# VectorE clamps the recurrence's exponents with minimum operations, ScalarE keeps only the exponential

## The diff under test

ScalarE's two Relu passes, which made the negated exponents from the two differences, go, and with them its drain. VectorE waits for its differences with a drain and makes the exponents with two minimum operations of 128x1024; the signal to ScalarE moves behind them. ScalarE's exponential loses its scale of -1. The signal's count and the order of everything else stay.

```diff
-            def negative_part(q):
+            def exponentials(q):
                 act.wait_ge(s_dg, q + 1)
-                A(ee[:, 2:4, :], ee[:, 0:2, :], ACT.Relu, scale=-1.0)
-
-            def positive_part(q):
-                A(ee[:, 0:2, :], ee[:, 0:2, :], ACT.Relu)
-
-            def exponentials(q):
-                act.drain()
-                A(ee[:, :, :], ee[:, :, :], ACT.Exp, scale=-1.0).then_inc(s_e, 1)
+                A(ee[:, :, :], ee[:, :, :], ACT.Exp).then_inc(s_e, 1)
...
                                 nc.scalar.copy(Vg[:, t, :], ps[:, PJ + t, :]).then_inc(s_Ve, 1)
-                                if more and t == 0:
-                                    negative_part(4 * b + 4 + g)
-                                if more and t == 1:
-                                    positive_part(4 * b + 4 + g)
                                 if more and t == 2:
                                     exponentials(4 * b + 4 + g)
...
                 v.scalar_tensor_tensor(ee[:, 1, :], Mx[:, 0:T], td[:, c:c + 1], kvr[:, 0, :], ALU.add,
-                                       ALU.subtract).then_inc(s_dg, 1)
+                                       ALU.subtract)
+                v.drain()
+                v.tensor_scalar(ee[:, 2:4, :], ee[:, 0:2, :], 0.0, None, ALU.min)
+                v.tensor_scalar(ee[:, 0:2, :], ee[:, 0:2, :], -1.0, 0.0, ALU.mult, ALU.min).then_inc(s_dg, 1)
```

More of the change, by code:

```diff
@@ L738, in _ @@
                 if j in EXPS_AT:
[L739 to L742, removed]
+                    exponentials(EXPS_AT.index(j))
                 if j == 39:
```

## The computation

```python
def step(carry, kv_t):
    num, den, mx = carry
    kt, vt = kv_t
    mfo = jnp.maximum(mx, kt + tf)
    e1 = jnp.exp(mx - mfo)
    e2 = jnp.exp(kt + tf - mfo)
    out = (e1 * num + e2 * vt) / (e1 * den + e2)
    mfs = jnp.maximum(mx + td, kt)
    e1s = jnp.exp(mx + td - mfs)
    e2s = jnp.exp(kt - mfs)
    return ((e1s * num + e2s * vt, e1s * den + e2s, mfs), out)
...
x = _layernorm(x + attn(x))
x = _layernorm(x + xattn(ctx_512, x))
x = _layernorm(x + ffn(x))
```

## Where the time went without the edit

| | before |
|---|---|
| median of three runs | 1967.68 us |
| profiled execution | 1968.11 us, span 1966.3 us |
| TensorE matmul busy | 1806.5 us, 92% |
| VectorE busy | 1322.7 us, 67% |
| ScalarE busy | 992.5 us, 50% |
| GpSimd busy | 694.5 us, 35% |
| chain that ended last | PE 55%, DVE 15%, ACT 10%, DVEq 7%, POOL 6% |

### Its profile

One profiled execution on the slowest core, in us unless ns is written; L12 is line 12 of the kernel. 1 busy time (PEld: TensorE's weight loads), 2 busy tenths in 40 slices (PEclk: granted clock), 3 DMA queues, 4 the chain that ended last, 5 costly groups with the idle time before them and its releaser, 6 DMA issues.

```text
span 1966.3 us, 22065 instructions
## 1 busy us (share of the span) xinstructions
PE 1806.5 (92%) x7392; PEld 1298.3 (66%) x7392; DVE 1322.7 (67%) x2643; ACT 992.5 (50%) x2030; POOL 694.5 (35%) x465
## 2 busy tenths in 40 slices
PE   8999988797889899999999989999999999999897
PEld 3443566565665776767766876777767877777576
DVE  7999776867676758788787578877866353434412
ACT  5565365656564356556652465666632354444221
POOL 2466253545453524234231223423403222222122
PEclk9999998898989999999999999999999999999899
DMA  6435525253535572332452634244244432332340
GB/s 254 139 118 215 216 73 197 83 190 129 189 121 217 199 271 84 147 148 85 155 226 107 225 117 159 75 158 161 84 181 166 171 150 86 129 128 86 129 168 25
DMA packets 36977, 293.05 MB, mean 149 GB/s; under 512 B 4464, under 2 KB 4848, under 8 KB 19968
## 3 DMA queue, kind: packets, MB, share of 16 engines
q1 hardware_dynamic: 36576, 290.55, 39.7%
q10 hardware_dynamic: 288, 1.10, 0.1%
HBM read 217.19 MB, written 74.45 MB: 148 GB/s over the span
## 4 chain that ended last, share of the span: by engine, by line
PE 55%; DVE 15%; ACT 10%; DVEq 7%; POOL 6%; issue 3%; DMA 3%; ACTq 0%; POOLq 0%; SPq 0%
PE ps L1298 12%; PE ps L1300 11%; PE ps L1299 11%; PE ps L1339 7%; PE ps L1371 5%; POOL sh L501 3%; DVE qk L888 2%; DVEq L109 2%; PE ps L1290 2%; ACT signs L661 2%; DMA ws<-in_wset 2%; DVE m L106 2%; POOL w L509 2%; PE ps L1436 1%; DVE PrPT L912 1%
## 5 line engine op out<-in xcount | busy, mean ns | idle before, releaser
L1298 PE MATMUL ps<-xh,w 128*128 128x512 f32 x768 | 304.0, 396 | 6.1 <-ACT rc L799 2.7
L1299 PE MATMUL ps<-xl,w 128*128 128x512 f32 x768 | 300.1, 391 | 0.0
L1300 PE MATMUL ps<-xh,w 128*128 128x512 f32 x768 | 299.8, 390 | 0.0
L501 POOL TENSOR_TENSOR sh<-sh,rope 128x512 f32<-128x512 f32 x128 | 192.6, 1506 | 286.2 <-ACT sh L685 240.8
L1339 PE MATMUL ps<-qk 128*128 128x128 f32 (+3 forms) x512 | 179.2, 471 | 28.0 <-DVE qk L888 28.0
L661 ACT ACTIVATE signs<-tk,cand,sgn 128x512 bf16<-128x512 f32 x186 | 150.5, 814 | 97.8 <-DVE cand L943 82.6
L1371 PE MATMUL ps<-PrPT,Vg 128*128 128x512 f32 (+3 forms) x512 | 165.7, 470 | 33.8 <-ACT PrPT L698 31.3
L1298 PE MATMUL ps<-w,oh 128*128 128x512 f32 x448 | 185.2, 413 | 2.5 <-POOL ol L520 2.5
L515 POOL TENSOR_TENSOR ol<-of,oh 128x512 fp32r<-128x512 f32 x64 | 83.4, 1303 | 277.5 <-ACT oh L710 277.5
L1299 PE MATMUL ps<-w,oh 128*128 128x512 f32 x448 | 178.6, 399 | 0.0
L1300 PE MATMUL ps<-w,ol 128*128 128x512 f32 x448 | 178.0, 397 | 0.0
(11 more groups left out here) (186 smaller groups left out, 3696.3 us busy)
## 6 DMA issues: line engine op xcount, KB each, us to landing
w<-w_scratch SPq DMA_DIRECT2D x72, 2048.0 KB, 7.9
w_scratch<-w SPq DMA_DIRECT2D x24, 2048.0 KB, 10.0
ws<-in_wset SPq DMA_DIRECT2D x48, 512.0 KB, 4.7
kvr_scratch<-h SPq DMA_DIRECT2D x48, 256.0 KB, 2.2
wkv<-kvr_scratch SPq DMA_DIRECT2D x16, 768.0 KB, 4.6
qk<-in_W SPq DMA_DIRECT2D x4, 1024.0 KB, 10.6
sim_scratch<-simst SPq DMA_DIRECT2D x4, 1024.0 KB, 5.6
wkv<-in_x SPq DMA_DIRECT2D x4, 1024.0 KB, 7.8
```

Source lines behind the costliest of these rows:

```text
L501: tt(sh[:, a, :], sh[:, a, :], rope[:, 1, :], ALU.mult).then_inc(s_rs, 1)
L1298: mm(dst, ah, bh, start=start, stop=False, skip_group_check=True)
L1299: mm(dst, ah, bl, start=False, stop=False, skip_group_check=True)
L1300: ins = mm(dst, al, bh, start=False, stop=stop, skip_group_check=True)
```

## Timing with the edit

Change in run time: -0.4%.

The kernel after takes 1960.45 us (median of 8 runs, 1957.56 to 1962.58), the kernel before 1967.88 us in the same comparison (8 runs). The ratio is 0.996, with a 95% interval of 0.9949 to 0.9971: 7.4 us less. The profiled execution took 1959.20 us, its span 1957.4 us.

The account below looks back on a forecast made before the run. TensorE, busy for most of the span, was taken to wait around the change for a chain through ScalarE and VectorE. Block 0's -7 us and the start's +2 made about 5 us less: 1963 us, 1957 to 1970 (8 in 10).

Parts of the forecast that it names:

- Block 0: Block 0's four groups: Relus and drain leave the chain, about 8 us; less VectorE's loss, about 7 us gained.
- VectorE's added time: Block 0's groups: most of the minimum operations' about 2 us per chain hides; a loss of 0.3 us per group.
- The room for VectorE's work: Block 0: about 3 us before the next rotation needs its sine product, hiding most of VectorE's added work.
- The start: Start, VectorE's serial top-k search: four times 2 us added, Relus leave about three times; a loss of about 2 us.
- Blocks 1 and 2: First groups: 2 us more from VectorE against 1.9 us less from the Relus; other groups also nothing.
- the other groups of those blocks: Blocks 1 and 2, last three groups: chain reaches the last Vg copy from TensorE without exponent work; nothing gained.
- The rival that the prediction named: All 16 chains: GpSimd stretches minimum operations, 1.5 us more each, about 1973 us; slower by over 0.2% given 0.15.

## Afterwards

### Why the prediction was right about the gain, and what its sum missed

The forecast was 1963 us with a range of 1957 to 1970, 5 us less than before; measured were 1960.45 us, 7.4 us less. Direction and range held, the size was too small by a third. What the change's own steps gained is near the forecast; a good part of the rest came with TensorE's clock, with a load, and with how VectorE and GpSimd happened to meet, none of which the sum held.

The main cause is the two Relus that left ScalarE's order in block 0's four attention groups. With the change in those four chains alone the kernel took 1960.6 us, with the change in the other twelve alone 1970.6 us, against 1967.9 us before. In those groups ScalarE stands between TensorE and its next products: three Vg copies, the exponent work, the last copy, then the transposed probabilities. Each Relu took 0.96 us of that chain; with them gone ScalarE's way through the group is some 2.05 us shorter. In the following, gains and losses of a stretch are the difference of two lags: how much sooner or later the same instruction started at the end of the stretch, less the same at its beginning, in the profiled executions.

**Block 0 was put at about 7 us net: right in its mechanism, a little too high.** ScalarE's way was 2.05 us shorter in each of the four groups, 8.2 us in all. VectorE's added time was to cost 0.3 us per group; it cost 1.1 us in the first and 0.3 in each of the others, 2.0 us. That leaves 6.2 us. The room for VectorE's work was put at about 3 us; its waits in that place add up to 1.7 us before. In all four groups the second minimum operation took some 1.8 us beside GpSimd's sine products. The 0.3 us held in the last three only because a later rotation there, which had taken 2.87 us beside GpSimd's work on the weights, took 2.08 after.

The traces give 5.7 us for the change in block 0 alone and 8.1 for the whole change. Much of the surplus is TensorE's clock. TensorE's eight products of the probabilities and Vg in the second group, before, after, and with the change in block 0 alone:

```profile
395.47 4.17 PE L1371 MATMUL ps<-PrPT,Vg 128*128 128x512 f32 x8
```

```profile
396.75 2.70 PE L1360 MATMUL ps<-PrPT,Vg 128*128 128x512 f32 x8
```

```profile
393.31 4.26 PE L1385 MATMUL ps<-PrPT,Vg 128*128 128x512 f32 x8
```

In all three TensorE had waited 3.0 us for the probabilities shortly before, and the granted clock was at the lower of its two levels (0.5 of full speed, 1.2 GHz) when it went on. In the whole change the clock rose to 2.4 GHz during these products (1.00 over their last 1.8 us); in the other two it stayed low nearly to their end (0.56 and 0.52 over the last 3.3 us). The kernel with the change in block 0 alone had no Relus there either and still took 4.26 us, so these 1.5 us do not come of their removal; why the clock rose sooner is not shown. A shorter stretch at the lower level in the third group makes another 1.1 us between the two changed kernels.

**The start was put at a loss of 2 us, as 8 us of minimum operations less 5 or 6 us of Relus: right.** With the clamp left out, neither Relus nor minimum operations, the start came out 5.7 us earlier, counted from the first scan; with the minimum operations in place of the Relus it came out 2.8 us later than before. So the Relus were worth 5.7 us there and the minimum operations cost some 8 us.

**Blocks 1 and 2 were put at nothing in every group: this step missed 2.9 us, of which some 0.8 are the relief's.** In the first group of block 1 ScalarE's relief outweighed VectorE's delay by 0.5 us, but TensorE's projection then became the limit and the group gained nothing; in the first group of block 2 the gain was 0.8 us. Another 1 us came in the second group of each block, and not from shorter work. In block 1, before, two of VectorE's normalisations and GpSimd's sine product fell together and VectorE needed 1.90 us; after, they fell apart and it needed 0.82. VectorE's and GpSimd's rows before, and the same instructions after:

```profile
844.84 1.90 DVE L912 TENSOR_SCALAR PrPT<-PrPT,rinv 128x384 f32<-128x384 f32 x2
845.16 1.29 POOL L501 TENSOR_TENSOR sh<-sh,rope 128x512 f32<-128x512 f32 x1 [4.02 <-ACT sh L685]
```

```profile
836.98 0.82 DVE L898 TENSOR_SCALAR PrPT<-PrPT,rinv 128x384 f32<-128x384 f32 x2
837.62 1.33 POOL L501 TENSOR_TENSOR sh<-sh,rope 128x512 f32<-128x512 f32 x1 [4.02 <-ACT sh L678]
```

The kernel with the change in block 0 alone won the same 1 us in both blocks with its Relus still in place there, and the kernel with the clamp left out won it in neither, so this is a matter of how the two engines fall, not of the Relus.

**For the other groups of those blocks "nothing" was right, but the reason was too short.** The prediction took the Relus to be off the chain and VectorE's work to be off it too. VectorE's work is not: with the minimum operations added and ScalarE's two passes kept, the kernel took 1986.2 us, 18.2 us more than before, and 11.0 us of that arose in blocks 1 and 2. In block 1's third group, before, ScalarE ended its exponential 0.13 us ahead of the Vg copy that TensorE released. The same change that delays VectorE frees ScalarE by some 2 us, so the delay does not reach TensorE. The rival that the prediction named, minimum operations stretched by GpSimd until the kernel takes about 1973 us, did stretch them (1.1 us in the mean, 0.7 alone), but this relief kept the delay out of blocks 1 and 2. Its price does not follow from its own term: 16 times 1.5 us is 24 us, which on top of 1963 us gives 1987 and not 1973.

**Not in the sum: 3.1 us in block 0's expert stage.** One load of staged weights in the chain landed sooner, before and after:

```profile
653.93 5.94 DMA ws<-in_wset
```

```profile
649.26 4.64 DMA ws<-in_wset
```

The stretch behind it was 1.3 us shorter, with TensorE's granted clock at 1.00 where it had been 0.97 in the mean, and with a second load that landed 0.3 us sooner. The windows of that stretch, before and after:

```profile
674.40:737.40 63.00, 60.10 (x264) 48.49 (x263) 39.27 (x81) 31.89 (x58) 21.68 (x13) 0.97 0.63 231
```

```profile
668.20:729.90 61.70, 57.62 (x260) 46.75 (x259) 39.25 (x81) 31.90 (x58) 21.63 (x13) 1.00 0.64 236
```

The columns are the stretch, its length, the busy times of TensorE, its weight loads, VectorE, ScalarE and GpSimd, the granted clock, the DMA share and GB/s. The two terms make 2.6 of the 3.1 us. They do not follow the change: the clock was 0.97 in the kernel with the clamp left out and 1.00 in the one that kept block 0's Relus, and the first load took 4.93 us in the kernel that kept all the Relus and was the slowest. Why they came out so is not settled.

**The clock in the measured times.** The granted clock, as a mean over the span, was 0.963 to 0.970 in the fifteen runs of the kernel before that stand beside the experiments, and 0.966 to 0.970 in the eight after. Where runs of both have the same figure they lie 3.0 to 5.5 us apart: at 0.970, 1962.7 us before against 1959.0 and 1959.2 after. So part of the 7.4 us goes with the clock. Whether the change itself raised it, through shorter waits of TensorE, is not shown.

### What to carry to other kernels

Moving work from one engine to another is priced group by group: find the stretches in which the engine that is relieved ends the wait, count its work only there, and count the added work on the other engine with the slack that it has. Four of sixteen chains carried the gain here, and doing it in those alone gave the same time as doing it everywhere.

Off the chain does not mean far from it. Compare the end of the engine's work with what released the next instruction; with a spare of 0.13 us, as in block 1's third group here, removing the work brought nothing there and delaying it cost nearly all of the delay.

A gain of 7 us in 1968 is within reach of things that no edit asked for. Before the size of a gain is put down to a term, compare how long the same instructions took in both traces, and the granted clock of the runs: here eight products of TensorE differed by 1.5 us with the same code around them.

### What the runs showed of the hardware

One-input operations on VectorE slow down beside GpSimd's work more than was expected. The two minimum operations of the start of block 0 in the kernel after, with GpSimd's sine products, in order of time:

```profile
257.02 0.69 DVE L974 TENSOR_SCALAR wkv<-wkv 128x1024 f32<-128x1024 f32 x1
257.25 3.31 POOL L501 TENSOR_TENSOR sh<-sh,rope 128x512 f32<-128x512 f32 x2 [5.60 <-ACT sh L678]
257.63 1.77 DVE L975 TENSOR_SCALAR wkv<-wkv 128x1024 f32<-128x1024 f32 x1
```

The first was issued 0.23 us ahead of GpSimd's product and took 0.69 us. The second was issued while GpSimd worked and took 1.77 us; the same pair took 0.69 and 0.69 us where GpSimd was idle. At the start, beside a GpSimd operation of 128x1024, one took 2.69 us. Each minimum operation that was stretched ended some 0.55 us behind the end of the GpSimd operation that was under way when it was issued: here GpSimd's first product ended at 258.85 us and the minimum operation at 259.40. The Trainium skill's page "SBUF — State Buffer", section "Who interferes with whom", says that a VectorE operation in a two-port mode, which `tensor_scalar` can enter, contends with GpSimd for a shared pair of ports, and that the one issued first holds the pair for its whole length while the other is fully blocked; these rows agree.

A minimum of 128x1024 takes 0.69 us alone, as long as a rotation's sum of two inputs of 128x512 (0.69 us) and less than the two-input difference of 128x512 (0.75 us). The Trainium skill's page "VectorE: DVE Perf Modes", section "The perf-mode tier table (the rule you actually need)", gives `tensor_scalar` on float32 in SBUF the rate 2x and `tensor_tensor` 1x; the rows agree.
